# Recurrence layer: upper sums of first visits formed by TensorE instead of VectorE

## The chip, the cores and the metric

The kernel runs on the eight cores of one Trainium2 chip, each with four of the 32 images. A core has five engines that run side by side and meet at semaphores: TensorE (PE; its weight loads are PEld), VectorE (DVE), ScalarE (ACT), GpSimd (POOL) and SyncE (SP), which issues most DMAs. The metric is the device time in microseconds of the slowest core for one execution of the whole program.

## The reference, cut to what matters

The program adds four layers to a residual stream `x` of 32 x 192 x 64 x 64 floats, each with a group norm ahead of it: a convolution, a Fourier layer, the recurrence (RWKV's WKV, in both directions) and a Fourier layer again. The change lies in the recurrence layer alone.

```python
def step(carry, kv_t):
    p, q, o = carry
    kt, vt = kv_t
    no = jnp.maximum(o, u + kt)
    A = jnp.exp(o - no)
    Bw = jnp.exp(u + kt - no)
    y = (A * p + Bw * vt) / (A * q + Bw)
    no2 = jnp.maximum(w + o, kt)
    A2 = jnp.exp(w + o - no2)
    B2 = jnp.exp(kt - no2)
    return ((A2 * p + B2 * vt, A2 * q + B2, no2), y)
...
x_bi = 0.5 * (x_fwd + x_bwd)
h = jax.nn.sigmoid(r) * x_bi
h = (h - mu) * jax.lax.rsqrt(var + LN_EPS) * ln_g + ln_b
out = jnp.einsum('btc,dc->btd', h, Wo)
```

Per token `y` is a fraction: an upper sum (values) over a lower sum (weights). Each is a running sum over earlier tokens, times a constant per channel, plus the token's own term.

## The kernel before, in words

The recurrence layer (`wkv_layer`) works through the core's four images as two pairs. A pair's 2 x 192 channels fill three tiles of 128 partitions, and its 4096 tokens are cut into eight chunks of 512. A unit `u` is one tile, one chunk and one direction: 48 units per pair, 96 in all. In a tile the forward direction runs up the chunks and the backward one down, in turn, so the first eight units (`r` = 0 to 7) visit each chunk for the first time and the next eight (`r` = 8 to 15, `second(u)`) for the second time, from the other side.

Each engine's program is written out in the order of the units, and each executes in its own order, waiting on semaphores:

- TensorE, step `v`: keys and values of unit `v + 2` if that is a first visit (`keys_and_values`, two products of 2 matmuls each; in the middle tile, 1, each product has one full matmul and two halves); in the second pair a piece of the first pair's final projection (`final`); then `fractions` of unit `v`; then up to two gate products. In `fractions` a sum is two matmuls into one bank of `frac_ps`: the running sum `past` times a diagonal matrix, plus the own term `own` times the identity. Before the change the lower sum (bank 0) is formed so for all units, the upper one (bank 1) for second visits alone.
- VectorE, unit `u`: the running maximum of unit `u + 1` (`top_scan`), `own_value`, `top_gap`, the first scan of `past`, then `divide` of unit `u - 1`, the second scan, `join` and `gating` of unit `u - 1` where that is a second visit, and for first visits `fractions`: one operation that forms the upper sum in SBUF (`ratio`). `divide` multiplies an upper sum by the reciprocal of the lower.
- ScalarE, step `v`: the exponentials of unit `v + 1`, copies of keys and values out of PSUM, then `invert` of unit `v`, a logarithm and an exponential that turn the lower sum into its reciprocal; gates; pieces of the final projection.

`frac_ps` has two banks, so the upper sum of a unit can be formed only when the `divide` of the unit before that used bank 1 has read it (semaphore `folded`). `own` has three buffers and `past` one per direction: the scans and the own terms of later units wait for the matmuls that read them (`frac_made`).

Of the kernel before, what the change touches and what calls it, by code (L numbers as in the profile page):

```python
# [22 lines left out]
ALU = mybir.AluOpType  # L23
# [1206 lines left out]
def wkv_layer(nc, xn, x_in, x_out, par, raw_in, raw_out, pairs=PAIRS):  # L1230
# [47 lines left out]
    def folds(u):  # L1278
        return u + seconds(u)
# [4 lines left out]
    def second_ahead_of(i, u):  # L1284

        q = i * BLOCKS + seconds(u) - 1
        return q // BLOCKS, q % BLOCKS // STEPS * 2 * STEPS + STEPS + q % STEPS

    def fractions_made(i, u, which):
        return i * folds(UNITS) + folds(u) + which + 1  # L1290
# [15 lines left out]
    with ExitStack() as ctx:  # L1306
# [149 lines left out]
        def _(act):  # L1456
# [27 lines left out]
            def exps(i, u):  # L1484
                t, d, body = unit(u)[0], unit(u)[2], BODY[unit(u)[2]]
                here, mine = gap[:, u % 2, :], own[:, u % 3, 0, body]
                n = i * 4 * UNITS + 4 * u
                if u >= 3:
                    act.wait_ge(frac_made, fractions_made(i, u - 3, second(u - 3)))

                act.wait_ge(trend, i * 3 * UNITS + 3 * u + 3)
                act.activation(mine, here, ACT.Relu, bias=col[:, MINUS_DECAY, t:t + 1]).then_inc(weighted, 1)  # L1492
                act.activation(here, here, ACT.Relu, bias=col[:, DECAY, t:t + 1], scale=-1.0).then_inc(weighted, 1)
                act.wait_ge(weighted, n + 1)
                act.activation(mine, mine, ACT.Exp, scale=-1.0).then_inc(weighted, 1)
                act.wait_ge(weighted, n + 2)
                act.activation(here, here, ACT.Exp, scale=-1.0).then_inc(weighted, 1)
# [94 lines left out]
        def _(pe):  # L1592
# [84 lines left out]
            def fractions(i, u):  # L1677
                t, s, d, c = unit(u)
                first = i == 0 and seconds(u) == 0
                image, last = second_ahead_of(i, u) if not first else (0, 0)  # L1680
                if i == 0 and u == 0:
                    pe.wait_ge(diagonals, 1)
                for which in range(2 if second(u) else 1):
                    pe.wait_ge(sums, i * 4 * UNITS + 4 * u + 3 + which)
                    if which == 0:
                        if i or u:
                            pe.wait_ge(inverse, i * 2 * UNITS + 2 * u - 1)
                    elif first:
                        pass
                    else:  # L1690
                        pe.wait_ge(folded, image * folds(UNITS) + folds(last) + 1)
# [29 lines left out]
        def _(dve):  # L1721
# [44 lines left out]
            def own_carry(i, u):  # L1766
                t, s, d, c = unit(u)
                at, end = EDGE[d], EDGE[1 - d]
                if u >= 3:
                    dve.wait_ge(frac_made, fractions_made(i, u - 3, second(u - 3)))  # L1770
# [13 lines left out]
            def past_scan(i, u, which):  # L1784
                t, s, d, c = unit(u)
                last = T - 1 if d == 0 else 0
                if u >= 2 and (which == 0 or second(u - 2)):
# [5 lines left out]
            def fractions(i, u):  # L1793
                t, s, d, c = unit(u)
                dve.wait_ge(sums, i * 4 * UNITS + 4 * u + 4)
                dve.scalar_tensor_tensor(out=ratio[:, u % 2, 1, :], in0=past[:, d, 1, :], scalar=col[:, PAST, t:t + 1],
                                         in1=own[:, u % 3, 1, BODY[d]], op0=ALU.mult, op1=ALU.add).then_inc(fraction, 1)

            def divide(i, u):
# [3 lines left out]
                if second(u):  # L1803
                    dve.wait_ge(inverse, i * 2 * UNITS + 2 * u + 2)
                    dve.wait_ge(frac_made, fractions_made(i, u, 1))
                    dve.tensor_tensor(over, frac_ps[:, 1, :], ratio[:, u % 2, 0, :], ALU.mult).then_inc(folded, 1)
                    return
                dve.wait_ge(inverse, i * 2 * UNITS + 2 * u + 2)
                dve.wait_ge(h_stored[slot], (i * uses + used) * 16)
                dve.tensor_tensor(h[:, slot, :], over, ratio[:, u % 2, 0, :], ALU.mult).then_inc(folded, 1)  # L1810
# [44 lines left out]
            def recurrence(i, before):  # L1855
# [23 lines left out]
                for u in range(UNITS):  # L1879
# [14 lines left out]
                    if not second(u):  # L1894
                        fractions(i, u)
# [242 lines left out]
```

## Time and profile before

| what | value |
|---|---|
| median of 3 runs | 2610.37 us (2610.13 to 2798.05) |
| the profiled execution | 2608.61 us |
| its slowest core, first to last instruction | 2606.8 us (core 4; the eight lie between 2590.5 and 2606.8) |
| VectorE busy, TensorE busy, ScalarE busy over the span | 2029.1, 2162.2, 1641.0 us |
| recurrence, first pair | about 1477 to 1790 us |
| recurrence, second pair | about 1803 to 2176 us |

The profiled execution's own time lies 1.8 us beyond its span and 1.8 us under the median. Shares of the whole span mix four layers with different limits; what counts for this change are stretches of the recurrence, half a tile each: eight first visits, then eight second visits. In a list in order of time a row's first number is its start; where the next row on the engine starts before the sum of start and duration, the two overlap, so what an operation costs its engine is the distance from start to start. A matmul of floats is two records of one instruction, shown as "x2".

### The profile page before, as it was taken

The page shows a single profiled execution, that of the slowest core. Times are in us where ns is not written, and L with a number is a line of the kernel's source. Part 1 is how long each engine was busy: PE and PEld are TensorE (multiplying, and loading weights), DVE is VectorE, ACT ScalarE, POOL GpSimd, SP SyncE. Part 2 cuts the span into 40 slices and gives each one's busy share as a digit, 9 for nine tenths or more (in the row PEclk, how much of TensorE's full clock was granted, in tenths as well). Part 3 has the DMA queues.
Part 4 walks back from the last instruction along what each step waited for, and adds up shares of the span by engine and source line. Part 5 has one row for each costly group of instructions (what it writes and reads, how often), then busy time and mean ns, then how long its engine had stood idle before and what let it go on. Part 6 is the DMA issues. An engine that isn't in the chain of part 4 may idle for free. (4 is left out here: it accounts for less than half of the span.)

```text
span 2606.8 us, 64477 instructions; the slowest of 8 cores (2590.5 to 2606.8 us)
## 1 busy us (share of the span) xinstructions
PE 2162.2 (83%) x26828; PEld 1493.2 (57%) x26828; DVE 2029.1 (78%) x4439; ACT 1641.0 (63%) x2505; POOL 401.5 (15%) x915
## 2 busy tenths in 40 slices
PE   2899999999999999675665679878898978775765
PEld 2799999999999955375553332333332322175553
DVE  5999999999899536665666599999999997665554
ACT  4999999999999612144422476776767775434422
POOL 2444444444444200000000000000000000000000
PEclk9999999999999989897777799999999998887778
DMA  8777777777777523250255200103121216650235
GB/s 269 242 236 241 236 239 235 239 237 234 239 238 239 183 93 130 99 174 1 81 210 164 57 12 21 61 8 130 39 103 41 101 41 217 201 173 1 85 109 170
DMA packets 117314, 380.00 MB, mean 146 GB/s; under 512 B 10272, under 2 KB 23328, under 8 KB 114208
## 3 DMA queue, kind: packets, MB, share of 16 engines
q1 hardware_dynamic: 110112, 363.30, 42.8%
q10 hardware_dynamic: 6912, 12.59, 1.3%
q8 instruction: 212, 3.47, 0.6%
q14 instruction: 78, 0.64, 0.1%
HBM read 312.50 MB, written 63.36 MB: 144 GB/s over the span
## 5 line engine op out<-in xcount | busy, mean ns | idle before, releaser
L273 ACT ACTIVATE stat_patches<-stat_patches,stat_shift,stat_rstd 128x384 f32<-128x384 f32 x1024 | 635.3, 692 | 85.7 <-POOL stat_shift L259 85.7
L412 DVE BATCH_NORM_STATS2 stat_raw<-stat_patches 64x6 f32<-64x384 f32 x1024 | 489.3, 534 | 24.7 <-DMA stat_patches<-patches 24.5
L302 PE MATMUL stat_conv_ps<-stat_patches,held 128*64 128x64 f32 x12288 | 414.2, 224 | 6.5 <-ACT stat_patches L273 5.5
L302 PEld LDWEIGHTS stat_conv_ps<-stat_patches,held 128*64 128x64 f32 x12288 | 384.8, 139 | 11.7 <-ACT stat_patches L273 6.5
L319 PE MATMUL stat_gram_ps<-stat_y 128*128 128x129 f32 x2048 | 296.8, 288 | 0.0
L319 PEld LDWEIGHTS stat_gram_ps<-stat_y 128*128 128x128 f32 x2048 | 247.9, 191 | 17.4
L279 ACT ACTIVATE stat_y<-stat_conv_ps 128x384 f32<-128x384 f32 x256 | 218.0, 852 | 3.7 <-PE stat_conv_ps L302 3.7
L446 DVE COPY stat_y<-stat_conv_ps 128x384 f32<-128x384 f32 x256 | 211.3, 826 | 7.3 <-PE stat_conv_ps L302 7.3
L257 POOL TENSOR_TENSOR stat_rstd<-stat_var,stat_half 128x8 f32<-128x8 f32 x128 | 213.2, 1666 | 10.7
L1790 DVE TENSOR_TENSOR_SCAN wkv_past<-wkv_own,wkv_past,wkv_gap 128x512 f32<-128x512 f32 x168 | 214.5, 1277 | 0.0
L1692 PE MATMUL wkv_frac_ps<-wkv_past,wkv_past_diag 128*128 128x512 f32 x288 | 163.2, 649 | 60.1 <-DVE wkv_past L1790 60.0
L324 PE MATMUL stat_gram_ps<-stat_y 128*64 128x65 f32 x2048 | 173.9, 228 | 0.0
L323 PE MATMUL stat_gram_ps<-stat_y 128*64 128x64 f32 x2048 | 173.7, 228 | 0.0
L1008 PE MATMUL f_vec_ps<-f_planes,f_conv 64*64 64x256 f32 x768 | 87.4, 569 | 98.1 <-DVE f_again L1197 65.2
L323 PEld LDWEIGHTS stat_gram_ps<-stat_y 128*64 128x64 f32 x2048 | 138.4, 137 | 31.1
L1693 PE MATMUL wkv_frac_ps<-wkv_own,wkv_ident 128*128 128x512 f32 x288 | 154.2, 618 | 0.0
L1692 PEld LDWEIGHTS wkv_frac_ps<-wkv_past,wkv_past_diag 128*128 128x128 f32 x288 | 48.6, 195 | 161.4 <-DVE wkv_past L1790 121.9
L324 PEld LDWEIGHTS stat_gram_ps<-stat_y 128*64 128x64 f32 x2048 | 138.4, 137 | 0.0
L1758 DVE TENSOR_TENSOR_SCAN wkv_top<-wkv_col,wkv_top,wkv_kvg 128x512 f32<-128x512 f32 x96 | 123.3, 1285 | 8.0 <-ACT wkv_kvg L1482 7.8
L1492 ACT ACTIVATE wkv_own<-wkv_gap,wkv_col 128x512 f32<-128x512 f32 x96 | 69.2, 720 | 88.5 <-DVE wkv_gap L1764 87.4
L1504 ACT ACTIVATE wkv_ratio<-wkv_frac_ps 128x512 f32<-128x512 f32 x96 | 57.0, 593 | 104.7 <-PE wkv_frac_ps L1693 104.6
L74 POOL TENSOR_TENSOR f_gn_rstd<-f_gn_var,f_gn_half 128x3 f32<-128x3 f32 x4 | 3.4, 851 | 745.3 <-DVE f_gn_sq L87 745.3
(278 smaller groups left out, 4187.8 us busy)
## 6 DMA issues: line engine op xcount, KB each, us to landing
stat_patches<-patches SPq DMA_DIRECT2D x256, 768.0 KB, 4.7
f_again<-after SPq DMA_DIRECT2D x24, 768.0 KB, 5.8
held<-after SPq DMA_DIRECT2D x20, 768.0 KB, 8.5
after<-wkv_h ACTq DMA_DIRECT2D x48, 256.0 KB, 2.0
wkv_h_again<-after SPq DMA_DIRECT2D x16, 768.0 KB, 7.8
after<-f_again SPq DMA_DIRECT2D x12, 768.0 KB, 6.0
out<-f_again SPq DMA_DIRECT2D x12, 768.0 KB, 6.6
held<-L_toeplitz SPq DMA_DIRECT2D x1, 6144.0 KB, 24.8
```

The costliest lines, as they stand in the source:

```text
L257: pool.tensor_tensor(rstd[:, d % 2, :], var[:, :], half[:, :], ALU.pow).then_inc(scale_steps, 1)
L273: ins = act.activation(at, at, ACT.Relu, bias=shift[:, n // 2 % 2, k:k + 1], scale=rstd[:, n // 2 % 2, k:k + 1])
L279: act.activation(to, of, ACT.Copy).then_inc(read_act, 1)
L302: ins = pe.matmul(conv_ps[64 * image:64 * image + 64, b % BANKS, PATCHES * c:PATCHES * (c + 1)], toeplitz[:, CHUNK * (s % CHUNKS) + GROUP ...
L319: ins = pe.matmul(bank[:, 0:2 * B3 + 1], here[:, n, 0:2 * B3], here[:, n, B3:CH + 1], start=(n == 0), stop=(n == PATCHES - 1), skip_group_ ...
L323: pe.matmul(bank[0:64, CORNER:CORNER + B3], a, a, start=False, stop=(n == PATCHES - 1), skip_group_check=True)
L324: ins = pe.matmul(bank[64:128, CORNER:CORNER + B3 + 1], c, here[:, n, 2 * B3:CH + 1], start=False, stop=(n == PATCHES - 1), skip_group_che ...
L412: ins = dve.bn_stats(raw[:, s % 2, image * JOBS + g, :], patches[0:64, s % BUFFERS, image, GROUP * g:GROUP * (g + 1), :].rearrange("p c n ...
L446: dve.tensor_copy(to, of).then_inc(read_dve, 1)
L1692: pe.matmul(frac_ps[:, which, :], past_diag[:, t, :], past[:, d, which, :], start=True, stop=False)
L1693: pe.matmul(frac_ps[:, which, :], ident[:, :], own[:, u % 3, which, BODY[d]], start=False, stop=True)\
L1790: dve.tensor_tensor_scan(flip(d, past[:, d, which, :]), flip(d, own[:, u % 3, which, SHIFTED[d]]), flip(d, gap[:, u % 2, :]), past[:, d, w ...
```

## The change

In `fractions` TensorE now forms both sums for every unit. VectorE's own `fractions` and its call go. `divide` reads bank 1 of `frac_ps` for every unit, and writes the output chunk `h` for a first visit, `ratio` for a second one, as before. The waits follow: bank 1 is handed over from unit to unit, and whoever waited for the last sum of a unit now waits for its second one in all units. There are 48 first visits.

```diff
--- before.py
+++ after.py
@@ -1281,13 +1281,8 @@
     def firsts(u):
         return u - seconds(u)
 
-    def second_ahead_of(i, u):
-
-        q = i * BLOCKS + seconds(u) - 1
-        return q // BLOCKS, q % BLOCKS // STEPS * 2 * STEPS + STEPS + q % STEPS
-
     def fractions_made(i, u, which):
-        return i * folds(UNITS) + folds(u) + which + 1
+        return 2 * (i * UNITS + u) + which + 1
 
     def kv_job(t, b, which):
         return t * JOBS + ORDER.index(b) * 2 + which
@@ -1486,7 +1481,7 @@
                 here, mine = gap[:, u % 2, :], own[:, u % 3, 0, body]
                 n = i * 4 * UNITS + 4 * u
                 if u >= 3:
-                    act.wait_ge(frac_made, fractions_made(i, u - 3, second(u - 3)))
+                    act.wait_ge(frac_made, fractions_made(i, u - 3, 1))
 
                 act.wait_ge(trend, i * 3 * UNITS + 3 * u + 3)
                 act.activation(mine, here, ACT.Relu, bias=col[:, MINUS_DECAY, t:t + 1]).then_inc(weighted, 1)
@@ -1676,19 +1671,15 @@
 
             def fractions(i, u):
                 t, s, d, c = unit(u)
-                first = i == 0 and seconds(u) == 0
-                image, last = second_ahead_of(i, u) if not first else (0, 0)
                 if i == 0 and u == 0:
                     pe.wait_ge(diagonals, 1)
-                for which in range(2 if second(u) else 1):
+                for which in range(2):
                     pe.wait_ge(sums, i * 4 * UNITS + 4 * u + 3 + which)
                     if which == 0:
                         if i or u:
                             pe.wait_ge(inverse, i * 2 * UNITS + 2 * u - 1)
-                    elif first:
-                        pass
-                    else:
-                        pe.wait_ge(folded, image * folds(UNITS) + folds(last) + 1)
+                    elif i or u:
+                        pe.wait_ge(folded, i * folds(UNITS) + (folds(u - 1) + 1 if u else 0) - (0 if u else 1))
                     pe.matmul(frac_ps[:, which, :], past_diag[:, t, :], past[:, d, which, :], start=True, stop=False)
                     pe.matmul(frac_ps[:, which, :], ident[:, :], own[:, u % 3, which, BODY[d]], start=False, stop=True)\
                         .then_inc(frac_made, 1)
@@ -1767,7 +1758,7 @@
                 t, s, d, c = unit(u)
                 at, end = EDGE[d], EDGE[1 - d]
                 if u >= 3:
-                    dve.wait_ge(frac_made, fractions_made(i, u - 3, second(u - 3)))
+                    dve.wait_ge(frac_made, fractions_made(i, u - 3, 1))
                 if s == 0:
                     dve.memset(own[:, u % 3, :, at:at + 1], 0.0).then_inc(sums, 1)
                 else:
@@ -1784,30 +1775,22 @@
             def past_scan(i, u, which):
                 t, s, d, c = unit(u)
                 last = T - 1 if d == 0 else 0
-                if u >= 2 and (which == 0 or second(u - 2)):
+                if u >= 2:
                     dve.wait_ge(frac_made, fractions_made(i, u - 2, which))
                 dve.wait_ge(sums, i * 4 * UNITS + 4 * u + 1 + which)
                 dve.tensor_tensor_scan(flip(d, past[:, d, which, :]), flip(d, own[:, u % 3, which, SHIFTED[d]]), flip(d, gap[:, u % 2, :]),
                                        past[:, d, which, last:last + 1] if s else 0.0, ALU.add, ALU.mult).then_inc(sums, 1)
 
-            def fractions(i, u):
-                t, s, d, c = unit(u)
-                dve.wait_ge(sums, i * 4 * UNITS + 4 * u + 4)
-                dve.scalar_tensor_tensor(out=ratio[:, u % 2, 1, :], in0=past[:, d, 1, :], scalar=col[:, PAST, t:t + 1],
-                                         in1=own[:, u % 3, 1, BODY[d]], op0=ALU.mult, op1=ALU.add).then_inc(fraction, 1)
-
             def divide(i, u):
                 t, s, d, c = unit(u)
                 slot, used, uses = slot_of(t, c)
                 over = ratio[:, u % 2, 1, :]
-                if second(u):
-                    dve.wait_ge(inverse, i * 2 * UNITS + 2 * u + 2)
-                    dve.wait_ge(frac_made, fractions_made(i, u, 1))
-                    dve.tensor_tensor(over, frac_ps[:, 1, :], ratio[:, u % 2, 0, :], ALU.mult).then_inc(folded, 1)
-                    return
                 dve.wait_ge(inverse, i * 2 * UNITS + 2 * u + 2)
-                dve.wait_ge(h_stored[slot], (i * uses + used) * 16)
-                dve.tensor_tensor(h[:, slot, :], over, ratio[:, u % 2, 0, :], ALU.mult).then_inc(folded, 1)
+                dve.wait_ge(frac_made, fractions_made(i, u, 1))
+                if not second(u):
+                    dve.wait_ge(h_stored[slot], (i * uses + used) * 16)
+                dve.tensor_tensor(over if second(u) else h[:, slot, :], frac_ps[:, 1, :], ratio[:, u % 2, 0, :], ALU.mult)\
+                    .then_inc(folded, 1)
 
             def join(i, u):
                 t, s, d, c = unit(u)
@@ -1891,8 +1874,6 @@
                     past_scan(i, u, 1)
                     if u >= 1:
                         join(i, u - 1)
-                    if not second(u):
-                        fractions(i, u)
                     if u >= 1:
                         gating(i, u - 1)
                     if u == AHEAD - 1 and i + 1 < pairs:
```


On TensorE, in the first visits of the first pair (`wkv_past_diag` is the diagonal matrix, `wkv_job_ps` the bank of keys and values); from one unit's sums to the next one's, before:

```order
L1692 MATMUL wkv_frac_ps<-wkv_past,wkv_past_diag 128x512 [waits wkv_inverse,wkv_sums]
L1693 MATMUL wkv_frac_ps<-wkv_own,wkv_ident 128x512
L1613 MATMUL wkv_job_ps<-held,wkv_wk 128x512 [waits wkv_job_read]
L1615 MATMUL wkv_job_ps<-held,wkv_wk 128x512
L1613 MATMUL wkv_job_ps<-held,wkv_wv 128x512 [waits wkv_job_read]
L1615 MATMUL wkv_job_ps<-held,wkv_wv 128x512
L1692 MATMUL wkv_frac_ps<-wkv_past,wkv_past_diag 128x512 [waits wkv_inverse,wkv_sums]
```


and with the change:

```order
L1683 MATMUL wkv_frac_ps<-wkv_past,wkv_past_diag 128x512 [waits wkv_inverse,wkv_sums]
L1684 MATMUL wkv_frac_ps<-wkv_own,wkv_ident 128x512
L1683 MATMUL wkv_frac_ps<-wkv_past,wkv_past_diag 128x512 [waits wkv_folded,wkv_sums]
L1684 MATMUL wkv_frac_ps<-wkv_own,wkv_ident 128x512
L1608 MATMUL wkv_job_ps<-held,wkv_wk 128x512 [waits wkv_job_read]
L1610 MATMUL wkv_job_ps<-held,wkv_wk 128x512
L1608 MATMUL wkv_job_ps<-held,wkv_wv 128x512 [waits wkv_job_read]
L1610 MATMUL wkv_job_ps<-held,wkv_wv 128x512
L1683 MATMUL wkv_frac_ps<-wkv_past,wkv_past_diag 128x512 [waits wkv_inverse,wkv_sums]
```


Two more matmuls stand in each first visit, and the second pair waits for `wkv_folded`, the VectorE multiplication of the unit before, and for `wkv_sums`, the second scan.

On VectorE, the third of these units (the scans of `past` are listed as SCALAR_TENSOR_TENSOR of `wkv_past`), before:

```order
L1781 TENSOR_TENSOR wkv_own<-wkv_own,wkv_kvg 128x512 [waits wkv_job_read,wkv_weighted]
L1764 TENSOR_TENSOR wkv_gap<-wkv_top,wkv_kvg 128x512 [waits wkv_trend]
L1790 SCALAR_TENSOR_TENSOR wkv_past<-wkv_own,wkv_past,wkv_gap 128x512 [waits wkv_sums,wkv_frac_made]
L1810 TENSOR_TENSOR wkv_h<-wkv_ratio 128x512 [waits wkv_h_stored2,wkv_inverse]
L1790 SCALAR_TENSOR_TENSOR wkv_past<-wkv_own,wkv_past,wkv_gap 128x512 [waits wkv_sums]
L1796 SCALAR_TENSOR_TENSOR wkv_ratio<-wkv_past,wkv_col,wkv_own 128x512 [waits wkv_sums]
L1750 COPY wkv_top<-wkv_top 128x1
```


and with the change:

```order
L1755 TENSOR_TENSOR wkv_gap<-wkv_top,wkv_kvg 128x512 [waits wkv_trend]
L1781 SCALAR_TENSOR_TENSOR wkv_past<-wkv_own,wkv_past,wkv_gap 128x512 [waits wkv_sums,wkv_frac_made]
L1792 TENSOR_TENSOR wkv_h<-wkv_frac_ps,wkv_ratio 128x512 [waits wkv_h_stored2,wkv_frac_made,wkv_inverse]
L1781 SCALAR_TENSOR_TENSOR wkv_past<-wkv_own,wkv_past,wkv_gap 128x512 [waits wkv_sums,wkv_frac_made]
L1741 COPY wkv_top<-wkv_top 128x1
```


The operation that wrote `wkv_ratio` is gone, the multiplication into `wkv_h` reads PSUM and waits for `wkv_frac_made` beside `wkv_inverse`, and the second scan has a wait for `wkv_frac_made` too.

## Rows read from the trace of the kernel before

**Rows 1.** Page, part 1: busy us, share of the span, instructions.

```profile
PE 2162.2 (83%) x26828; PEld 1493.2 (57%) x26828; DVE 2029.1 (78%) x4439; ACT 1641.0 (63%) x2505; POOL 401.5 (15%) x915
```

**Rows 2.** Stretches, half a tile each: span; busy PE, PEld, DVE, ACT, POOL; clock, DMA.

```profile
1477.00:1529.00 52.00, 41.65 (x89) 16.24 (x88) 51.35 (x74) 36.25 (x65) 0.00 (x0) 0.97 0.00 1
1529.00:1580.00 51.00, 44.84 (x104) 17.09 (x104) 50.70 (x76) 38.91 (x61) 0.00 (x0) 0.97 0.07 26
1580.00:1634.00 54.00, 48.94 (x127) 14.86 (x126) 53.35 (x78) 37.29 (x66) 0.00 (x0) 0.94 0.04 15
1634.00:1686.00 52.00, 46.21 (x112) 17.46 (x112) 50.65 (x76) 40.49 (x63) 0.00 (x0) 1.00 0.19 71
1686.00:1740.00 54.00, 42.59 (x92) 16.82 (x91) 53.73 (x78) 35.84 (x64) 0.00 (x0) 0.97 0.03 10
1740.00:1790.00 50.00, 39.77 (x95) 16.71 (x96) 48.63 (x79) 35.97 (x56) 0.85 (x1) 0.97 0.44 149
1803.00:1864.00 61.00, 56.31 (x135) 21.24 (x133) 58.94 (x86) 42.93 (x73) 0.00 (x0) 0.97 0.06 18
1864.00:1926.00 62.00, 56.05 (x139) 20.25 (x140) 60.93 (x92) 47.68 (x75) 0.00 (x0) 1.00 0.23 80
1926.00:1995.00 69.00, 66.08 (x178) 19.13 (x177) 66.74 (x99) 46.18 (x79) 0.00 (x0) 0.98 0.24 80
1995.00:2058.00 63.00, 58.28 (x147) 21.18 (x146) 60.90 (x91) 50.60 (x78) 0.00 (x0) 1.00 0.18 63
2058.00:2123.00 65.00, 55.06 (x135) 20.28 (x133) 64.38 (x95) 43.59 (x75) 0.00 (x0) 1.00 0.21 69
2123.00:2176.00 53.00, 40.21 (x75) 14.68 (x76) 49.35 (x73) 37.78 (x57) 0.00 (x0) 0.87 0.43 144
```

**Rows 3.** DVE by line and shape: busy us, mean ns, idle before.

```profile
L1796 DVE SCALAR_TENSOR_TENSOR wkv_ratio<-wkv_past,wkv_col,wkv_own 128x512 f32<-128x512 f32 x48 | 36.1, 751 | 1.6
L1806 DVE TENSOR_TENSOR wkv_ratio<-wkv_frac_ps,wkv_ratio 128x512 f32<-128x512 f32 x48 | 32.1, 668 | 2.4 <-PE wkv_frac_ps L1693 2.3
L1810 DVE TENSOR_TENSOR wkv_h<-wkv_ratio 128x512 f32<-128x512 f32 x48 | 32.0, 668 | 1.1 <-ACT wkv_ratio L1506 1.1
```

**Rows 4.** Order of time on DVE: start us, us; a first visit, then a second.

```profile
1522.41 1.28 DVE L1790 TENSOR_TENSOR_SCAN wkv_past<-wkv_own,wkv_past,wkv_gap 128x512 f32<-128x512 f32 x1
...
1524.39 0.15 DVE L1750 COPY wkv_top<-wkv_top 128x1 f32<-128x1 f32 x1
...
1528.74 1.28 DVE L1790 TENSOR_TENSOR_SCAN wkv_past<-wkv_own,wkv_past,wkv_gap 128x512 f32<-128x512 f32 x1
1529.94 0.13 DVE L1750 COPY wkv_top<-wkv_top 128x1 f32<-128x1 f32 x1
...
1533.68 0.67 DVE L1806 TENSOR_TENSOR wkv_ratio<-wkv_frac_ps,wkv_ratio 128x512 f32<-128x512 f32 x1
```

**Rows 5.** Order of time on PE, middle tile: first visits, then second ones.

```profile
1591.36 1.12 PE L1692 MATMUL wkv_frac_ps<-wkv_past,wkv_past_diag 128*128 128x512 f32 x2
...
1597.20 1.13 PE L1692 MATMUL wkv_frac_ps<-wkv_past,wkv_past_diag 128*128 128x512 f32 x2
...
1915.61 1.13 PE L1692 MATMUL wkv_frac_ps<-wkv_past,wkv_past_diag 128*128 128x512 f32 x2
...
1917.43 1.02 PE L1692 MATMUL wkv_frac_ps<-wkv_past,wkv_past_diag 128*128 128x512 f32 x2
...
1919.15 1.02 PE L1613 MATMUL wkv_job_ps<-held,wkv_wk 128*128 128x512 f32 x2
...
1923.17 1.12 PE L1692 MATMUL wkv_frac_ps<-wkv_past,wkv_past_diag 128*128 128x512 f32 x2
```

**Rows 6.** ACT by line and shape.

```profile
L1506 ACT ACTIVATE wkv_ratio<-wkv_ratio 128x512 f32<-128x512 f32 x96 | 60.5, 630 | 3.1
L1504 ACT ACTIVATE wkv_ratio<-wkv_frac_ps 128x512 f32<-128x512 f32 x96 | 57.0, 593 | 104.7 <-PE wkv_frac_ps L1693 104.6
```

**Rows 7.** Waits of DVE in the second pair (1803 to 2187): total, times, longest.

```profile
DVE wkv_ratio L1806 <- PE wkv_frac_ps L1693: 2.3, 2, 1.9
```

## The prediction

> **What bounds the kernel now.** I read the page first, then stretches, then single rows. On the page TensorE is busy 2162 us of the span and VectorE 2029 us [rows 1]; that mixes four layers and decides nothing. The stretches cut the recurrence into twelve halves of a tile, eight units each; first, third, fifth and so on hold the first visits, which alone change [rows 2]. Look at two columns there. VectorE is busy 51.35 of 52, 53.35 of 54 and 53.73 of 54 us in the first visits of the first pair: it sets the pace. TensorE is busy 41.65, 48.94 and 42.59 us, so it idles 10.4, 5.1 and 11.4 us. In the second pair, which also carries the final projection of the first, both are nearly full: TensorE 56.31 of 61, 66.08 of 69 and 55.06 of 65 us, VectorE 58.94, 66.74 and 64.38. TensorE idles only 4.7, 2.9 and 9.9 us there. VectorE hardly ever waits for it yet: 2.3 us in two waits in the whole second pair [rows 7]. The recurrence is bound by VectorE, with TensorE close behind.
>
> Two rows say what "close" means. In the middle tile TensorE starts the sums of one first visit at 1591.36 and of the next at 1597.20, 5.84 us later [rows 5]; VectorE needs 1528.74 - 1522.41 = 6.33 us from second scan to second scan [rows 4].
>
> **What goes.** 48 operations that form an upper sum, 751 ns each [rows 3]. What one costs VectorE is read from start to start: with it, the second scan begins at 1522.41 and the next unit's first copy at 1524.39, 1.98 us; without it 1528.74 to 1529.94, 1.20 us [rows 4]. So 0.78 us a unit, 6.2 us per stretch of eight, 48 x 0.78 = 37.4 us in all. A first visit then needs 6.33 - 0.78 = 5.55 us of VectorE. 37.4 us is the most that the change can give.
>
> **What comes.** 48 times a second pair of matmuls. One such pair runs from 1917.43 to 1919.15 [rows 5], 1.72 us; 13.8 us per stretch of eight, 48 x 1.72 = 82.6 us of TensorE in all. Each first visit then carries keys, values and two sums. The trace holds this very load, in the last second visits of a tile, which make keys and values for the middle tile: from 1915.61 to 1923.17 [rows 5], 7.56 us. In the outer tiles keys and values are four plain matmuls, about two more pairs, so a unit is some 4 x 1.72 = 6.9 us by estimate. Against VectorE's 5.55 us TensorE is the slower engine in both, even before pieces of the final projection are added.
>
> **What moves without a price.** The multiplication by the reciprocal now reads PSUM for first visits too. The trace has both kinds: 668 ns from PSUM, 668 ns from SBUF [rows 3]. Nothing is added for it.
>
> The Trainium skill, in "VectorE: DVE Perf Modes", section "The TRN2 errata — SBUF-src ops pay a fixed extra latency per instruction", gives VectorE a larger fixed cost for PSUM sources (120 cycles) than for SBUF sources (58), at 0.96 GHz. By that the 48 multiplications would cost some 48 x 65 ns = 3 us more, an estimate from that page. The two equal rows speak against it, and they decide.
>
> The new waits are these. The second pair on TensorE waits for the multiplication of the unit before (one bank) and for the second scan behind it on VectorE; behind it on TensorE stand the gates and the keys and values of unit v + 2. The multiplication waits for the second pair; behind it on VectorE stand the second scan, joins, gates and the final projection's sums. The waits for `own` and `past` buffers move from the lower to the upper sum, and look two and three units back, where the sums are long done: nothing. No DMA is added or moved.
>
> **The sum, by stretch.** In a stretch of first visits TensorE has 13.8 us more to do and its idle time to do it in. What doesn't fit is 13.8 minus the idle time [rows 2]: 3.4, 8.7 and 2.4 us in the first pair, 9.1, 10.9 and 3.9 us in the second; together 38.4.
>
> Part of that need not show, since TensorE may fall behind before VectorE stands. First, a lag. The second scan of a unit that begins at 1528.74 lasts 1.28 us, to 1530.02, and the multiplication of that unit starts at 1533.68 [rows 4]; 3.66 us, of which the pair takes 1.72, so 1.9 us are to spare at the start of a stretch. Second, the three gate products after units 6 and 7, two matmuls or 1.72 us each, 5.2 us: they may slide into the next half, which had VectorE as its bound and 6.2, 5.8, 10.2, 6.0, 4.7 and 12.8 us of idle TensorE [rows 2]. That idle time is partly needed as it is, so I take half, 2.6 us. The allowance is 4.5 us a stretch. The six stretches then change by -1.1, +4.2, -2.1, +4.6, +6.4 and -0.6 us: **+11.4 us**. VectorE's saving (6.2 us) is a floor that none of them reaches. The second visits keep their own work.
>
> The bounds come from the allowance. With all of it, 7.1 us, the six give -3.7, +1.6, -4.7, +2.0, +3.8 and -3.2: -4.2 us. With none of it, +38.4 us. I take the middle of the gates because the second halves of the second pair, 6.0 and 4.7 us idle, have little room for more.
>
> From the profiled execution: 2608.6 + 11.4 = 2620.0 us. That execution lay 1.8 us under the median of 2610.4, so against the median it is 2621.8. I say 2621, 0.4% slower.
>
> **Rivals.** 2% is about what a measurement of this kernel can tell from no change: 52 us, 2558 to 2663.
>
> *TensorE has room after all (faster).* If its busy time overstates its load, the second pairs fit beside VectorE's work, and the whole 37.4 us comes back: 2573 us against the median. It decides at the point where a first visit costs TensorE under 5.55 us. For it: VectorE is the fuller engine in all six stretches [rows 2], and TensorE's records overlap (a pair of records lasts 1.02 us, the next begins earlier). Against it: from start to start, which overlap can't inflate, the same load took 7.56 us [rows 5]. Chance 0.08. The Trainium skill says this in "Perfetto Trace Analysis", section "Identifying the Most-Contended Engine": matmul occupancy is no good measure of TensorE, its headroom is judged by the busy share of weight loads, VectorE's by occupancy. Weight loads are busy 28 to 35% of the first-visit stretches, in the column PEld [rows 2]; by that rule TensorE has room, and the time is this rival's. The distances from start to start speak against it here.
>
> *The lag is taken up whole.* All of the allowance is used: 2606 us, and down to 2596 if VectorE also gains at the seams of the stretches, where I counted nothing. Chance 0.12.
>
> *The loop through bank 1 stands on its own (much slower).* Sum, multiplication and scan chase each other: pair 1.72 us, multiplication 0.67 [rows 3], scan 1.28 [rows 4], and again the pair. If TensorE has nothing to do in the meantime, each first visit adds multiplication and scan, 1.95 us, to TensorE's new 1.72: 48 x 3.67 = 176 us, less the idle time of the six stretches (44.4) and what VectorE saves (37.4): up to +94, 2705 us. It decides where keys, values and the lower pair (4.0 + 1.8 us in the middle tile [rows 5]) take less than those 1.95 us, or where the reciprocal (593 + 630 ns [rows 6]) ends after the upper pair does. Both have room: 5.8 against 1.95, 1.72 against 1.22. After units 5 and 6 no keys and values follow, and there alone the loop is near. Chance 0.07, a part of it below 2663.
>
> **Numbers.** Forecast 0.73, with its own range 2604 to 2649; TensorE has room 0.08; lag taken up whole 0.12; loop 0.07. The range from 2596 to 2648 holds the forecast but for its edges (0.70) and the third case but for its (0.11): 0.81. Over 2% faster is nearly shut out, as 37.4 us are 1.4%: 0.01. Slower by over 2% needs most of the loop: 0.06. Within: 0.93.
>
> **What the profile after would show.** No row of 751 ns that writes `wkv_ratio` from `wkv_past`, and 96 more records at each of the two matmul lines of the sums (two records a matmul). TensorE busy at least 50 of each first-visit stretch, its idle time there under some 4 us. A new wait of VectorE's multiplication for `wkv_frac_ps`, 20 to 60 us in all where it was 2.3, nearly all of it in first visits. From sums to sums about 6.9 us in outer tiles and 7.6 in the middle one. The first pair about as long as before, the second some 10 us longer. What would make me wrong: VectorE busy 98% in first visits with units of 5.55 us (TensorE had room), waits on VectorE while TensorE idles too (the loop), or second visits that lengthen, as the gates that slid into them have no place there.

## The result

The changed kernel takes 2639.1 us (median of four runs) where the kernel before takes 2610.6: a ratio of 1.0103, 95% interval 1.008 to 1.0126. One of the four runs took 2915.7 us with one die at a lower granted clock; the ratio leaves such runs out, and the other three lie at 2633.7 to 2640.8 with a median of 2637.4. It is about 27 us slower. The forecast was 2621 with a range of 2596 to 2648. The direction and the range held; the size was forecast as 11.4 us and came out at more than twice that.

The profiled execution took 2633.7 us; its slowest core is core 1, from which the rows of the changed kernel are taken (those of the kernel before are from core 4). First the page's shares of that core, the counterpart of [rows 1]:

```profile
PE 2234.3 (85%) x27020; PEld 1533.7 (58%) x27020; DVE 1996.2 (76%) x4391; ACT 1643.1 (62%) x2505; POOL 400.0 (15%) x915
```

TensorE has gained 72 us of busy time and VectorE has lost 33. Now the stretches, cut where units 0 and 8 of a tile begin on this core, columns as in [rows 2]: span; busy PE, PEld, DVE, ACT, POOL; granted clock; DMA. First visits of the first pair (with the second visits of the first tile between), then first visits of the second pair:

```profile
1479.00:1529.00 50.00, 49.72 (x116) 21.51 (x115) 44.19 (x67) 33.52 (x60) 0.00 (x0) 1.00 0.00 1
1529.00:1584.00 55.00, 48.76 (x110) 18.91 (x110) 53.09 (x76) 41.93 (x65) 0.00 (x0) 0.94 0.06 24
1584.00:1642.00 58.00, 57.69 (x153) 19.27 (x150) 46.94 (x70) 34.24 (x61) 0.00 (x0) 1.00 0.04 14
...
1698.00:1750.00 52.00, 51.72 (x121) 22.59 (x120) 46.64 (x67) 34.48 (x61) 0.00 (x0) 1.00 0.04 16
...
1817.00:1881.00 64.00, 63.76 (x156) 25.48 (x155) 50.94 (x75) 41.87 (x71) 0.00 (x0) 1.00 0.02 7
...
1950.00:2019.00 69.00, 67.99 (x183) 21.54 (x182) 57.56 (x86) 43.00 (x73) 0.00 (x0) 1.00 0.24 80
...
2092.00:2152.00 60.00, 60.00 (x148) 24.18 (x147) 55.72 (x83) 39.51 (x68) 0.00 (x0) 1.00 0.22 75
```

In all six stretches of first visits TensorE now idles at most 1.0 us where it idled 3 to 11 [rows 2]; VectorE, at 51.35 of 52 us before, is down to 44.19 of 50. The bound has changed hands in most of these units. The granted clock is 1.00 in these six, TensorE's upper level of 2.4 GHz throughout.

The pace of TensorE in the middle tile, start of one unit's sums to the next:

```profile
1614.89 1.12 PE L1683 MATMUL wkv_frac_ps<-wkv_past,wkv_past_diag 128*128 128x512 f32 x2
...
1616.71 1.02 PE L1683 MATMUL wkv_frac_ps<-wkv_past,wkv_past_diag 128*128 128x512 f32 x2
...
1622.46 1.13 PE L1683 MATMUL wkv_frac_ps<-wkv_past,wkv_past_diag 128*128 128x512 f32 x2
...
1630.02 1.12 PE L1683 MATMUL wkv_frac_ps<-wkv_past,wkv_past_diag 128*128 128x512 f32 x2
```

7.57 and 7.56 us, as the same load took in the second visits before [rows 5]. In outer tiles VectorE's units follow each other at 6.87 us, the distance of the starts of `own_value`, but not all of them: on core 4 the fifth and sixth unit of the first tile of the first pair and the third to sixth of its third tile. Ahead of the sums of units 6 and 7 TensorE makes no keys and values, and the last first visit of these tiles takes 5.52 us, VectorE's own pace. In the second pair the distances vary with the pieces of the final projection. Of VectorE's multiplications (line, mean ns, idle before) and of its waits (total, times, longest):

```profile
L1792 DVE TENSOR_TENSOR wkv_h<-wkv_frac_ps,wkv_ratio 128x512 f32<-128x512 f32 x48 | 32.7, 680 | 34.7 <-ACT wkv_ratio L1501 31.2 <-issue 3.4
L1792 DVE TENSOR_TENSOR wkv_ratio<-wkv_frac_ps,wkv_ratio 128x512 f32<-128x512 f32 x48 | 32.2, 671 | 7.5 <-PE wkv_frac_ps L1684 7.5
...
DVE wkv_h L1792 <- ACT wkv_ratio L1501: 31.2, 18, 3.4
DVE wkv_top L1749 <- ACT wkv_kvg L1477: 23.0, 30, 2.2
DVE wkv_ratio L1792 <- PE wkv_frac_ps L1684: 7.5, 7, 2.7
```

VectorE now stands 42.2 us before its multiplications (34.7 and 7.5), where it was 3.5 [rows 3]. The waits for copied keys (`wkv_top`) are a second thing to see: 23 us that the forecast has no word on. The name at the end of the first wait needs care. The engine named is ScalarE, the maker of the reciprocal. One such wait in order of time, on the three engines:

```profile
1632.70 1.02 PE L1684 MATMUL wkv_frac_ps<-wkv_own,wkv_ident 128*128 128x512 f32 x2
...
1632.67 0.63 ACT L1501 ACTIVATE wkv_ratio<-wkv_ratio 128x512 f32<-128x512 f32 x1
...
1633.82 0.69 DVE L1792 TENSOR_TENSOR wkv_h<-wkv_frac_ps,wkv_ratio 128x512 f32<-128x512 f32 x1 [1.08 <-ACT wkv_ratio L1501]
```

The reciprocal ends at 1633.30, the upper sum at 1633.72, the multiplication starts at 1633.82. It waited for TensorE. So it is in all 18 of these waits: the upper sum ends after the reciprocal, and the multiplication follows it at once.

**Where the time went, stretch by stretch.** The distance between the starts of `own_value` (line 1781 before, 1772 after) of units 0, 8, 16 and so on, core 4 of both executions, after minus before in us. "First" is units 0 to 7 of a tile, "second" units 8 to 15 (in the last tile of a pair up to the start of its last unit).

| tile | forecast, first | first | second |
|---|---|---|---|
| pair 1, tile 0 | -1.1 | -0.8 | +1.0 |
| pair 1, tile 1 | +4.2 | +4.8 | +2.3 |
| pair 1, tile 2 | -2.1 | +0.8 | +1.0 |
| pair 2, tile 0 | +4.6 | +6.1 | +1.9 |
| pair 2, tile 1 | +6.4 | +3.6 | +6.4 |
| pair 2, tile 2 | -0.6 | -2.0 | +3.6 |
| sum | +11.4 | +12.5 | +16.2 |

From unit 0 of the first pair to the last unit of the second that is 699.9 us before and 728.9 after; 0.3 of the 29.0 lies between the pairs and in no column. Cores 0, 1 and 7 give +8.0, +11.4 and +11.2 for the first visits and, the last tile left out, +13.1, +14.2 and +11.6 for the second. The forecast of the first visits held to a microsecond in sum on core 4 and to 3 us in each; the miss lies in the second visits, for which nothing was forecast. Of the last figure, +3.6, only a part is sure: the last unit but one of that stretch took about 9 us on some cores and 5.5 on others, in the runs below too. Its first unit is steady: on all eight cores it grew from 7.64 us to 10.88.

The loss of the second visits has a place. From the start of unit 8 to that of unit 11, summed over the six tiles, each of the eight cores takes 15.2 us more than the kernel before (there the cores agree to 0.1 us). Nearly all of the +16.2 lies in these three units behind the seam, where first visits end and second ones begin.

### The profile page after: what moved, and what is told of

Read it like the earlier page. It is cut to its first block and busy times, and to the rows that moved or that the text cites. A ratio compares the mean times of both kernels' runs of the same rounds, so it can differ in the third digit from the quotient of the medians.

```text
span 2631.9 us, 64909 instructions; the slowest of 8 cores (2613.0 to 2631.9 us)
## 1 busy us (share of the span) xinstructions
PE 2234.3 (85%) x27020; PEld 1533.7 (58%) x27020; DVE 1996.2 (76%) x4391; ACT 1643.1 (62%) x2505; POOL 400.0 (15%) x915
## 5 line engine op out<-in xcount | busy, mean ns | idle before, releaser
L1683 PE MATMUL wkv_frac_ps<-wkv_past,wkv_past_diag 128*128 128x512 f32 x384 | 209.0, 626 | 21.5 <-DVE wkv_past L1781 21.5
L1684 PE MATMUL wkv_frac_ps<-wkv_own,wkv_ident 128*128 128x512 f32 x384 | 199.7, 602 | 0.0
L1683 PEld LDWEIGHTS wkv_frac_ps<-wkv_past,wkv_past_diag 128*128 128x128 f32 x384 | 68.1, 193 | 139.1 <-issue 80.4
L1684 PEld LDWEIGHTS wkv_frac_ps<-wkv_own,wkv_ident 128*128 128x128 f32 x384 | 74.5, 194 | 95.2 <-issue 95.2
```

Of the source, the lines that this page charges most:

```text
L1683: pe.matmul(frac_ps[:, which, :], past_diag[:, t, :], past[:, d, which, :], start=True, stop=False)
L1684: pe.matmul(frac_ps[:, which, :], ident[:, :], own[:, u % 3, which, BODY[d]], start=False, stop=True)\
```

## The experiments

Ratios are to the kernel before on the same chip. "First" and "second" are the sums of the table's columns for that run on core 4, second visits without the last tile's. For the changed kernel they are +12.5 and +12.6. Theory A is the forecast's: TensorE has too little time. Its rivals in turn: the hand-over of bank 1 between the engines costs the time; a loop through ScalarE does; second visits lose for a reason of their own. The columns of every run are taken against the one profile of the kernel before.

**e1_load_alone.** TensorE's load without the hand-over.

```diff
+    def upper_on_pe(i, u):
+        t, r = divmod(u, 2 * STEPS)
+        return second(u) or (True)
...
-    for which in range(2 if second(u) else 1):
+    for which in range(1 + last_sum(i, u)):
```

`last_sum` is 1 where `upper_on_pe` holds; waits for buffers are counted from it. `divide` and VectorE's `fractions` stay as before.

> The kernel before, with one thing added: TensorE forms the upper sum of first visits too, into bank 1, and nobody reads it; VectorE still forms its own and keeps its 0.78 us a unit. The multiplication's wait for bank 1 and TensorE's wait for that multiplication are absent in first visits. Theory A, TensorE is short of time (82.6 us more in stretches that have 44 us idle): as slow as the changed kernel, 2630 to 2645 us, units of 6.9 us in outer tiles and 7.6 in the middle one. Theory B, the hand-over of bank 1 between TensorE and VectorE costs the time: no hand-over here, so near the kernel before, 2608 to 2616 us.

1.0125 (1.0108 to 1.0143); first +19.8, second +6.7. The load alone, with no wait between the engines at bank 1 in first visits and with VectorE's operation still there, costs what the change costs. Theory A stands and the hand-over falls. And since the operation's absence in the changed kernel makes no difference to the total, its 37 us of VectorE have bought nothing there: the 7 us by which the changed kernel's first visits are better come mostly from units 6 and 7, where TensorE makes no keys and values, and its second visits lose 6 us more. The waits for `own` and `past` buffers look at the upper sums here too, so this run doesn't separate them from the load; but in the changed kernel no scan of VectorE is listed as waiting for them.

**e2_half_load.** Half of TensorE's new load, all waits kept.

```diff
+    alone = which == 1 and not second(u)
-    pe.matmul(frac_ps[:, which, :], past_diag[:, t, :], past[:, d, which, :], start=True, stop=False)
-    pe.matmul(frac_ps[:, which, :], ident[:, :], own[:, u % 3, which, BODY[d]], start=False, stop=True)
+    ins = pe.matmul(frac_ps[:, which, :], past_diag[:, t, :], past[:, d, which, :], start=True, stop=alone)
+    if not alone:
+        ins = pe.matmul(frac_ps[:, which, :], ident[:, :], own[:, u % 3, which, BODY[d]], start=False, stop=True)
```

> The changed kernel, but the upper sum of a first visit is one matmul, not two: the own term is left out of it. All waits stay. Theory A: TensorE gets 0.86 us a unit more instead of 1.72, 41.3 us in all, less than the 44.4 us that idle; units of about 6.0 us in outer tiles and 6.7 in the middle one; time near the kernel before, 2595 to 2615 us. Theory B: the hand-over stands as it was, 2622 to 2636 us.

1.0006 (0.9989 to 1.0024), 2613 us; first -9.6, second +10.5. Inside A's range, and units in the first pair follow each other at 6.00 us in outer tiles and 6.70 in the middle one, as expected. The first visits gain, and the second visits give it all back. So second visits lose even where first visits have become faster.

**e3_no_upper.** VectorE relieved, TensorE as before.

```diff
-    dve.tensor_tensor(h[:, slot, :], over, ratio[:, u % 2, 0, :], ALU.mult)
+    dve.tensor_tensor(h[:, slot, :], own[:, u % 3, 1, BODY[d]], ratio[:, u % 2, 0, :], ALU.mult)
...
-    if not second(u):
-        fractions(i, u)
```

> The kernel before without the VectorE operation that forms the upper sum of first visits; the multiplication reads the own term instead, so the running part is left out. TensorE is as before. If VectorE alone bounded the recurrence, all of 48 x 0.78 = 37.4 us comes back: 2572 us. Theory A: TensorE's idle time per stretch limits it (5.1 us in the middle tile of the first pair, 4.7 and 2.9 in the first two tiles of the second), so 6.2 + 5.1 + 6.2 + 4.7 + 2.9 + 6.2 = 31 us: 2576 to 2586 us.

0.9941 (0.9915 to 0.9967), some 15 us; first -19.6. Neither expectation held: the gain is about half of the smaller one. VectorE, core 4, an outer tile of the first pair, start, duration and what ended the idle time before:

```profile
1499.53 1.28 DVE L1758 TENSOR_TENSOR_SCAN wkv_top<-wkv_col,wkv_top,wkv_kvg 128x512 f32<-128x512 f32 x1 [0.44 <-ACT wkv_kvg L1482]
1500.73 0.67 DVE L1781 TENSOR_TENSOR wkv_own<-wkv_own,wkv_kvg 128x512 f32<-128x512 f32 x1
...
1505.53 1.28 DVE L1758 TENSOR_TENSOR_SCAN wkv_top<-wkv_col,wkv_top,wkv_kvg 128x512 f32<-128x512 f32 x1 [0.44 <-ACT wkv_kvg L1482]
1506.73 0.67 DVE L1781 TENSOR_TENSOR wkv_own<-wkv_own,wkv_kvg 128x512 f32<-128x512 f32 x1
...
DVE wkv_top L1758 <- ACT wkv_kvg L1482: 22.3, 29, 2.6
```

Units follow each other at 6.00 us, not 5.55, and in each VectorE waits 0.44 us for the keys that ScalarE copies. There is a loop that the forecast did not see: the gap of unit u + 1 on VectorE, the four operations of `exps` on ScalarE, behind them the two copies, then the maximum scan of unit u + 2, which needs the copied keys, and its gap. At 6.33 us of VectorE work a unit it was hidden by a third of a microsecond.

**e4_seam_back.** The changed kernel with units 6 and 7 of each tile as before; `divide` too now goes by `upper_on_pe`.

```diff
+    return second(u) or (r not in (6, 7))
```

> The changed kernel, but in units 6 and 7 of each tile, the last two first visits, VectorE forms the upper sum as before. Theory S: the 16 us that second visits lost come from the lag with which TensorE enters them (the lower sum of unit 8 late, ScalarE's gates and exponentials late behind it); without 3.4 us of TensorE's work at the seam that loss falls under 5 us, and the time to 2618 to 2630 us. Rival: second visits lose for a reason of their own (waits that moved from lower to upper sums); they still lose over 12 us, and the time stays at 2634 us or more.

1.0105 (1.0077 to 1.0133), 2638 us: the time expected by theory S was missed. The stretches show both halves of it: second falls from +12.6 to +4.8, as theory S had it, and first rises from +12.5 to +20.1, since VectorE's operation is back in units where TensorE had time. In units 8 to 10 of the six tiles, where the changed kernel loses 15.2 us, 3.2 are left (2.1 to 5.1 on the eight cores). What TensorE does in units 6 and 7 is thus the cause of about 12 us of the second visits' loss; taking it away in this way costs 7.6 us in the first visits, and the time shows no difference.

What the lag does is seen in the rows, all from the first tile of the first pair. TensorE begins the lower sum of unit 8, before and, with what stands ahead of it, after:

```profile
1528.30 1.13 PE L1692 MATMUL wkv_frac_ps<-wkv_past,wkv_past_diag 128*128 128x512 f32 x2 [2.10 <-DVE wkv_past L1790]
```

```profile
1531.86 1.02 PE L1608 MATMUL wkv_job_ps<-held,wkv_wr 128*128 128x512 f32 x2
1532.72 1.02 PE L1610 MATMUL wkv_job_ps<-held,wkv_wr 128*128 128x512 f32 x2
1533.58 1.02 PE L1683 MATMUL wkv_frac_ps<-wkv_past,wkv_past_diag 128*128 128x512 f32 x2
```

Before, TensorE has stood 2.10 us for VectorE's scan; after, it comes from a gate product without a pause, so the sum stands behind TensorE's own work. ScalarE around the gates that follow unit 8, before and after:

```profile
1530.32 0.60 ACT L1504 ACTIVATE wkv_ratio<-wkv_frac_ps 128x512 f32<-128x512 f32 x1 [0.80 <-PE wkv_frac_ps L1693]
...
1531.59 1.28 ACT L1514 ACT_TABLE_LOAD   x1
...
1534.48 1.28 ACT L1515 ACT_TABLE_LOAD   x1
1535.78 0.73 ACT L1492 ACTIVATE wkv_own<-wkv_gap,wkv_col 128x512 f32<-128x512 f32 x1
```

```profile
1535.49 0.60 ACT L1499 ACTIVATE wkv_ratio<-wkv_frac_ps 128x512 f32<-128x512 f32 x1 [1.62 <-PE wkv_frac_ps L1684]
...
1536.78 1.28 ACT L1509 ACT_TABLE_LOAD   x1
...
1539.67 1.28 ACT L1510 ACT_TABLE_LOAD   x1
1540.96 0.73 ACT L1487 ACTIVATE wkv_own<-wkv_gap,wkv_col 128x512 f32<-128x512 f32 x1
```

And `own_value` of units 8 and 10 on VectorE, before and after:

```profile
1525.78 0.67 DVE L1781 TENSOR_TENSOR wkv_own<-wkv_own,wkv_kvg 128x512 f32<-128x512 f32 x1
...
1538.18 0.69 DVE L1781 TENSOR_TENSOR wkv_own<-wkv_own,wkv_kvg 128x512 f32<-128x512 f32 x1
```

```profile
1529.92 0.67 DVE L1772 TENSOR_TENSOR wkv_own<-wkv_own,wkv_kvg 128x512 f32<-128x512 f32 x1
...
1543.37 0.69 DVE L1772 TENSOR_TENSOR wkv_own<-wkv_own,wkv_kvg 128x512 f32<-128x512 f32 x1 [1.00 <-ACT wkv_gap L1492]
```

Counted from the start of unit 8's `own_value`, the logarithm of its lower sum begins 4.54 us later before the change (1530.32 - 1525.78) and 5.57 with it. Behind it stand in ScalarE's order a table load, three gates, a second table load and the exponentials that unit 10 needs: they begin at 10.00 and 11.04. VectorE stands 1.00 us for them, and unit 10 begins at 12.40 and 13.45. Here one microsecond of lag on TensorE goes through ScalarE's queue undiminished. In the middle tile of the second pair, and at the seam of the last tile, the lag itself shows in addition, as waits of unit 7's multiplication, which falls into the second stretch:

```profile
2024.90 0.69 DVE L1792 TENSOR_TENSOR wkv_h<-wkv_frac_ps,wkv_ratio 128x512 f32<-128x512 f32 x1 [2.99 <-ACT wkv_ratio L1501]
...
2158.03 0.69 DVE L1792 TENSOR_TENSOR wkv_h<-wkv_frac_ps,wkv_ratio 128x512 f32<-128x512 f32 x1 [3.13 <-ACT wkv_ratio L1501]
```

**e5_no_upper_copies.** e3 with the loop cut.

```diff
-    exps(i, v + 1)
     if not second(v + 1):
         copy(i, v + 1, 1)
     if v + 2 < UNITS and not second(v + 2):
         copy(i, v + 2, 0)
+    exps(i, v + 1)
```

> As e3_no_upper (running part of the upper sum of first visits left out), and ScalarE copies keys and values of the units ahead before the exponentials of a step, not after them. In e3 the outer tiles ran at 6.00 us a first visit where VectorE has 5.5 us of work, with 0.44 us of wait for the copied keys in each. Theory L, a loop VectorE - exponentials - copy of the keys - VectorE sets 6.00 us: it is cut here, units of 5.5 us in outer tiles, 5 to 10 us less than e3_no_upper, 2586 to 2592 us. Rival, TensorE's load alone sets the floor: as e3_no_upper, 2595 to 2599 us.

0.9899 (0.9877 to 0.9921), 2583 us, a little under the range expected; first -31.7: by stretch -6.7, -5.9, -6.2, -2.8, -3.9, -6.2. The loop is shown: the same units now begin 5.53 us apart, and the wait is gone.

```profile
1496.92 1.28 DVE L1758 TENSOR_TENSOR_SCAN wkv_top<-wkv_col,wkv_top,wkv_kvg 128x512 f32<-128x512 f32 x1
...
1502.45 1.29 DVE L1758 TENSOR_TENSOR_SCAN wkv_top<-wkv_col,wkv_top,wkv_kvg 128x512 f32<-128x512 f32 x1
...
1507.97 1.28 DVE L1758 TENSOR_TENSOR_SCAN wkv_top<-wkv_col,wkv_top,wkv_kvg 128x512 f32<-128x512 f32 x1
```

In sum that is what e3 was expected to give from TensorE's idle time, 31 us (6.2, 5.1, 6.2, 4.7, 2.9, 6.2); the stretches agree to about 1 us but for the fourth, which gave 2.8 instead of 4.7.

**e6_where_idle.** The change only where TensorE idled.

```diff
+    return second(u) or r in {(0, 0): (1, 3, 6, 7), (0, 1): (6, 7), (0, 2): (1, 3, 6, 7),
+                              (1, 0): (6, 7), (1, 1): (6,), (1, 2): (3, 5, 6, 7)}[i, t]
```

> The change in 19 of the 48 first visits, chosen where TensorE idled before: units 6 and 7 of nearly every tile, and units 1 and 3 or 3 and 5 in outer tiles. Theory A: TensorE's 33 us more fit into its idle time and VectorE gains 0.33 to 0.78 us in each: 6 to 13 us less than before, 2597 to 2606 us in terms of a median of 2610. Rival, the lag at the seam eats the gain (gates late, exponentials late): 2608 us or more.

1.0012 (0.9998 to 1.0026); first -8.6, second +14.7. The set above holds 17 units, not the 19 of the expectation. The rival held: with units 6 and 7 on TensorE, units 8 to 10 lose 12.0 us on every core. That it takes the path shown at e4, through ScalarE's queue, is inferred from there.

**e7_on_pool.** GpSimd forms the upper sums.

```diff
-    dve.scalar_tensor_tensor(out=ratio[:, u % 2, 1, :], in0=past[:, d, 1, :], scalar=col[:, PAST, t:t + 1], ...)
+    pool.tensor_scalar(ratio[:, u % 2, 1, :], past[:, d, 1, :], col[:, PAST, t:t + 1], None, ALU.mult)
+    pool.tensor_tensor(ratio[:, u % 2, 1, :], ratio[:, u % 2, 1, :], own[:, u % 3, 1, BODY[d]], ALU.add)
```

> The kernel before with the upper sums of first visits formed by GpSimd, which idles there: a multiplication by the constant and an addition. TensorE as before. If GpSimd doesn't disturb VectorE, the gain of e3_no_upper, 0.6%: 2593 to 2600 us. Rival: GpSimd and VectorE slow each other at SBUF, operations of VectorE with two SBUF inputs grow over their 668 ns, and the time is 2610 to 2640 us.

1.0088 (1.0063 to 1.0113); first +12.0. The rival held. GpSimd, then VectorE, in the same stretch of core 4:

```profile
1497.62 1.65 POOL L1464 TENSOR_TENSOR wkv_ratio<-wkv_ratio,wkv_own 128x512 f32<-128x512 f32 x1
...
1504.54 1.27 POOL L1464 TENSOR_TENSOR wkv_ratio<-wkv_ratio,wkv_own 128x512 f32<-128x512 f32 x1
...
1497.66 0.66 DVE L1803 TENSOR_TENSOR wkv_own<-wkv_own,wkv_kvg 128x512 f32<-128x512 f32 x1
1498.24 1.57 DVE L1784 TENSOR_TENSOR wkv_gap<-wkv_top,wkv_kvg 128x512 f32<-128x512 f32 x1
...
1504.57 1.78 DVE L1803 TENSOR_TENSOR wkv_own<-wkv_own,wkv_kvg 128x512 f32<-128x512 f32 x1
```

While GpSimd's addition runs, one multiplication or subtraction of VectorE takes 1.57 or 1.78 us instead of 0.67. The Trainium skill, "GPSIMD Engine Reference", section "1. Specifications", says that GpSimd's SBUF interfaces are shared with VectorE and that VectorE's instructions with two SBUF inputs contend. These rows agree, though not for each: the one that began at 1497.66 kept its 0.66 us. Of the 96 `own_value` on this core 25 took 1.52 to 1.78 us, where in the kernel before the longest took 0.69.

**e8_on_pool_copies.** Both edits, e7 and e5's.

> As e7_on_pool, with ScalarE's copies ahead of the exponentials as in e5. Undisturbed, the gain of e5: 2583 to 2592 us. If GpSimd disturbs VectorE, no better than e7_on_pool by more than 8 us.

1.0073 (1.005 to 1.0096); first +6.1. Some 4 us better than e7, as the disturbed case had it.

**e9_copies.** The kernel before with e5's order of copies alone.

> The kernel before with one edit: ScalarE copies keys and values ahead of the exponentials. VectorE has 6.33 us of work a first visit in it, more than the loop's 6.00 us, so the loop should not bind: 0 to 6 us less than before (the first units of a tile and the waits for copied keys, 5 us in all). If it is faster by more than 8 us, the loop bound more than the first visits.

1.001 (0.9999 to 1.0021); first -1.3. No gain, where up to 6 us were expected. With 6.33 us of VectorE work the loop of 6.00 us binds nothing.

**e10_idle_copies.** The loop cut, and the change in units with idle TensorE that leave unit 7 alone.

```diff
+    return second(u) or r in {(0, 0): (1, 3, 5, 6), (0, 1): (6,), (0, 2): (1, 3, 5, 6),
+                              (1, 0): (6,), (1, 1): (6,), (1, 2): (4, 5, 6)}[i, t]
```

> As e9_copies, and TensorE forms the upper sum in 14 first visits: units 1, 3, 5 and 6 of the outer tiles of the first pair, unit 6 of three other tiles, units 4 to 6 of the last. Theory: the loop is cut, so a unit gains 0.78 us where TensorE has time, and unit 7 stays on VectorE, so the seam is free of lag: 8 to 14 us less than before. Rival, the lag at the seam comes back with unit 6: no better than e9_copies by more than 3 us.

0.9957 (0.9944 to 0.9971), 2598 us; first -12.5, second +4.0. It is faster than both kernels, by 11 us and, by the two ratios, some 38. 14 units at 0.78 us are 10.9. Units 8 to 10 lose 2.2 us, as in e9 (2.3): with unit 7 on VectorE the seam costs nothing more, though unit 6 is on TensorE.

**e11_idle_no_seam.** As e10, with units 1 and 3 of two tiles and 4 and 5 of one.

> As e10_idle_copies with 6 units only, 1 and 3 in the outer tiles of the first pair, 4 and 5 of the last tile: none near the seam. 6 x 0.78 = 4.7 us less than e9_copies if nothing stands against it; if e10's eight further units cost more at the seam than they give, this one is the faster of the two.

0.999 (0.9975 to 1.0006); first -5.9, second +2.4. The stretches show the 4.7 us expected, the time does not show them clearly. The eight more units of e10 pay.

**e12_after_copies.** The changed kernel with e5's order of copies.

> The changed kernel with ScalarE's copies ahead of the exponentials. Theory A, TensorE sets its first visits at 6.9 and 7.6 us: cutting a loop of 6.00 us gives nothing, within 6 us of the changed kernel (ratio to before 1.007 to 1.013). Theory L, the loop through the copies made the change slow: clearly under that, ratio under 1.003.

1.0094 (1.0081 to 1.0107); first +10.2, second +17.2. As theory A had it: where TensorE sets 6.9 and 7.6 us, a loop of 6.00 us is no matter. The waits for copied keys in the changed kernel were slack, not cause: on core 4 they fall from 23.5 to 7.1 us, and VectorE's waits for the exponentials (`wkv_gap`, ahead of `own_value`) rise from 9.2 to 28.4 in their place.

## Why the prediction was right or wrong

- *What goes.* 0.78 us a unit as work: right (e10's 14 units gave about that). As a gain it was not to be had whole: e3 gave 15 us of 37.4, since the loop through ScalarE's copies stands at 6.00 us, 0.33 under VectorE's pace, and with that loop cut e5 gave 26. The forecast's floor of 5.55 us for a first visit missed the loop; it did no harm to the sum only because TensorE was slower still, which was luck.
- *What comes.* 1.72 us a pair, units of 6.9 and 7.6 us: right, 6.87 and 7.56, though not in units 6 and 7 of a tile. It is the cause: e1 carries this load without the hand-over and is as slow.
- *No price for PSUM.* Right enough: 680 ns for the multiplications of first visits against 668 [rows 3], 0.6 us in all. The 3 us that the forecast estimated from the fixed costs in the Trainium skill, "VectorE: DVE Perf Modes", section "The TRN2 errata — SBUF-src ops pay a fixed extra latency per instruction", were not there.
- *The allowance.* 4.5 us a stretch gave +11.4 for the first visits; +12.5 was measured, and 8.0 to 12.5 on the eight cores. That the sum came so close is partly luck: half of the gates was a choice between bounds of -4.2 and +38.4, and single stretches missed by up to 2.9 us, some up and some down. How the allowance splits into lag and gates no run measured.
- *The second visits.* This is the step that failed. "The second visits keep their own work", priced at nothing, cost +16.2 us (+12.6 without the last tile), of which 15.2 lie in units 8 to 10, on every core. 2.6 of the 4.5 us of allowance were gate products that slide past the seam. I had looked whether TensorE has idle time there for them, not at who stands behind the lower sum of unit 8 on ScalarE. The forecast did name longer second visits as a sign of being wrong, but its range has no term for them; that 2639 lies inside it is partly luck. About 12 of the 15.2 us are shown by e4 to come from units 6 and 7, and the rows there show the way from TensorE's lag to VectorE in one tile. The other 3.2 are open: e9, with no more load on TensorE, shows 2.3 us in the same units (median of its cores) and e11 0.3, so they may be variation between executions.
- *What the profile would show.* TensorE's idle time under 4 us: right, 1 us or less. A wait of 20 to 60 us at the multiplications: right, 42 us, 34.7 of them in first visits. The first pair about as long as before and the second 10 us longer: wrong, +9 and +20, since both have second visits.
- *The rivals.* TensorE has no room: its weight loads are busy 22 of 50 us in the first stretch, 43%, while it idles 0.3 us. The loop through bank 1 did not stand on its own: e1 is as slow without it, and among TensorE's waits in the changed kernel's recurrence there is none for the multiplication. The Trainium skill, "Perfetto Trace Analysis", section "Identifying the Most-Contended Engine", judges TensorE's headroom by the matmul work done against the peak and by the busy share of weight loads. The forecast's rival took the second measure alone; by it TensorE would be more than half empty in that stretch, where it idles 0.3 us.

## What to carry to other kernels

Work moved from the fullest engine to one that is nearly as full is priced by the idle time of the second in that very stretch, start to start; here 83 us of load met 44 us of holes. A lag that an engine may have is not free at the end of the stretch: look who queues behind its last result, in an order that something else (a table load, a gate) makes long. Before a saving is booked as a gain, find the next slowest loop, as here the 6.00 us through ScalarE's copies; a version with that loop cut and the load placed only in holes, away from the last unit before the seam, won where the whole change lost (e10, 11 us).

## What the runs showed of the hardware

In e7 two of VectorE's two-input operations took 1.57 and 1.78 us instead of 0.67 beside an addition on GpSimd, which itself took 1.65 and 1.27 us; a third that began 0.04 us after such an addition took 0.66. Over the recurrence of one core it was 25 of 96 `own_value` that took 1.52 us or more. With TensorE busy without holes the granted clock was 1.00 in all six stretches of first visits, where it was 0.94 to 1.00 before [rows 2].
